# A fused decoder layer: bulk loads after the first stacks, stacks on two queues, first scores earlier, causal mask in 32-row blocks

### Which function is being tuned?

```python
x = layernorm(x + attention1(x))        # 16 query heads, 4 key heads, causal
x = layernorm(x + experts(x, tokens))   # the weights are the context ctx_2048
x = layernorm(x + ffn(x))               # attention 2 (16 heads, causal) modulates the gate

def attention1(x):
    q, k, v = x @ Wq.T + bq, x @ Wk.T + bk, x @ Wv.T + bv      # heads of 16
    q, k = rope(q), rope(k)
    att = softmax(where(causal, q @ k.T / 4, -inf))
    return (att @ v) @ Wo.T + bo

def experts(x, tokens):                 # each token goes to one of 4 experts by its id
    return where(expert_of(tokens) == e, (silu(x @ C[e].T) * (x @ C[e].T)) @ C[e], 0)
```

### What does the change do?

The causal mask's blocks shrink from 64 to 32 rows: seven mask rows in the stacks instead of three, and triangle matmuls with 32 rows of contraction and 32 output rows, each at its own place on the diagonal of the array. The token array `X`, the output bias and the token ids are loaded by SyncE after the second MAXT; the weights `wo1`, `wo2` and `a_in` are loaded after the first stacks. For the first half of the tokens the six stack copies of each PROJ are shared between the SyncE and ScalarE queues. Attention 1 has three part buffers, the third in `yT`. The first scores stand before the projections of the second half of the tokens. GpSimd adds the bias before it makes the expert masks.

```diff
-BLOCK = 64
+BLOCK = 32
@@ ORDER
-    PROJ 0 0 k 0; PROJ 0 0 q 0; PROJ 0 0 q 1; V 0 0; PROJ 0 1 k 0; PROJ 0 1 q 0; V 0 1; S 0 0 0; S 0 0 1;
-    S 0 0 2; S 0 0 3; MAXT 0 0; S 0 1 0; S 0 1 1; PROJ 0 1 q 1;
+    PROJ 0 0 k 0; PROJ 0 0 q 0; PROJ 0 0 q 1; V 0 0; S 0 0 0; S 0 0 1; S 0 0 2; S 0 0 3; MAXT 0 0; V 0 1;
+    PROJ 0 1 k 0; S 0 1 0; PROJ 0 1 q 0; S 0 1 1;
     # attention 1: the loop over groups
-    ST 0 0 0; ST 0 0 1; S 0 1 2; S 0 1 3; PV 0 0 0; S 0 2 0; MAXT 0 1; PV 0 0 1; EVAC 0 0 0; WOA; ST 0 0 2;
-    S 0 2 1; S 0 2 2; ST 0 0 3; TURN 0 0 0; PV 0 0 2; ST 0 1 0; PV 0 0 3; EVAC 0 0 1; SPLIT ctx 0;
+    ST 0 0 0; ST 0 0 1; PROJ 0 1 q 1; S 0 1 2; S 0 1 3; PV 0 0 0; MAXT 0 1; PV 0 0 1; EVAC 0 0 0; WOA; ST 0 0 2;
+    S 0 2 0; S 0 2 1; S 0 2 2; ST 0 0 3; TURN 0 0 0; PV 0 0 2; ST 0 1 0; PV 0 0 3; EVAC 0 0 1; SPLIT ctx 0;
@@
+def split_before(step):
+
+    n = NTH[step]
+    back = 3 if step[1] == 0 else 2 if n > ATTN1_PROJ + 2 else 3
+    return step_at("PROJ", n - back) if n > back else None
+
+def terms_of(step, queue):
+
+    if step[1] == 0 and step[2] == 0:
+        return range(queue, TERMS, 2)
+    return range(TERMS) if queue == SPQ else range(0)
@@
+        late_parts = over("yT", 0, "late_parts", [P, PARTS, HALF], BF16)
+        def parts_at(step):
+
+            n = NTH[step]
+            if n <= ATTN1_PROJ:
+                return late_parts if n % 3 == 0 else parts[:, n % 3 - 1]
+            return parts[:, (n - 1) % 2]
@@ sync, in the loop over steps
-                for term in range(TERMS):
+                for term in terms_of(step, SPQ):
@@
+                if step == ("MAXT", 0, 1):
+                    sp.dma_start(X[:], x_tok).then_inc(in_x, DMA_DONE)
+                    sp.dma_start(bo1_sb[:], bo1.partition_broadcast(P)).then_inc(in_x, DMA_DONE)
+                    sp.dma_start(ids[:], token_ids.partition_broadcast(P)).then_inc(in_ids, DMA_DONE)
@@ gpsimd, at V 0 1
-                    expert_masks()
                     pool.wait_ge(in_x, 2 * DMA_DONE)
                     for t in range(TILES):
                         ins = pool.tensor_tensor(X[:, t, :], X[:, t, :], bo1_sb[:], ALU.add)
                     ins.then_inc(bias_added, 1)
+                    expert_masks()
@@ scalar; the mask rows are loaded first, then
-            act.dma_start(ids[:], token_ids.partition_broadcast(P)) \
-                .then_inc(in_ids, DMA_DONE)
+            act.dma_start(wv1_sb[:], wv1).then_inc(in_v1, DMA_DONE)
+            act.dma_start(bv1_sb[:], bv1.partition_broadcast(P)).then_inc(in_v1, DMA_DONE)
+
+            for step in (("PROJ", 0, 0, "k", 0), ("PROJ", 0, 0, "q", 0), ("PROJ", 0, 0, "q", 1)):
+                _, _, u, w, m = step
+                act.wait_ge(split_done, NTH[step])
+                heads = rows_of(step) // HD
+                of, dst = (Q_PARTS, qs) if w == "q" else (K_PARTS, ks)
+                for term in terms_of(step, ACTQ):
+                    act.dma_start(dst[term:STACK:TERMS, u, P // HD * m:P // HD * m + heads, :],
+                                  parts_at(step)[0:rows_of(step), of[term], :]) \
+                        .then_inc(stacked[step], DMA_DONE)
+                if w == "k":
+                    act.dma_start(xT[:, :, HALF:TOKENS], x_feat[:, :, HALF:TOKENS]).then_inc(in_x2, DMA_DONE)
+
+            act.wait_ge(stacked["PROJ", 0, 0, "q", 1], TERMS * DMA_DONE)
             for dst, src in ((wo1_sb, wo1), (wo2_sb, wo2), (a_sb, a_in)):
                 act.dma_start(dst[:], src).then_inc(in_attn, DMA_DONE)
-            act.dma_start(X[:], x_tok).then_inc(in_x, DMA_DONE)
-            act.dma_start(bo1_sb[:], bo1.partition_broadcast(P)).then_inc(in_x, DMA_DONE)
@@ vector, in split
-                if n > 2:
-                    dve.wait_ge(stacked[step_at("PROJ", n - 2)], TERMS * DMA_DONE)
+                if split_before(step):
+                    dve.wait_ge(stacked[split_before(step)], TERMS * DMA_DONE)
@@ tensor, in mask_blocks
-                        ins = mm(heads[s, :, s], ident16[:, s], triangles[:], start=False, stop=True,
-                                 skip_group_check=True, tile_position=(0, at))
+                        ins = mm(heads[s, :, s], ident16[s, s], triangles[s], start=False, stop=True,
+                                 skip_group_check=True, tile_position=(at, at))
```

More of the change, by code:

```diff
@@ L184 @@
 NTH, RING_AT, TAIL = count_steps()
+ATTN1_PROJ = sum(s[:2] == ("PROJ", 0) for s in PLAN)
 def step_at(kind, n):
     return [s for s in PLAN if s[0] == kind][n - 1]
+def split_before(step):
+    n = NTH[step]
+    back = 3 if step[1] == 0 else 2 if n > ATTN1_PROJ + 2 else 3
+    return step_at("PROJ", n - back) if n > back else None
 def rows_of(step):
     return KV_HEADS * HD if step[1] == 0 and step[3] == "k" else P
+SPQ, ACTQ = 0, 1
+def terms_of(step, queue):
+    if step[1] == 0 and step[2] == 0:
+        return range(queue, TERMS, 2)
+    return range(TERMS) if queue == SPQ else range(0)
 def step_count(kind, a):
@@ L396, in stack @@
                 of, dst = (Q_PARTS, qs) if w == "q" else (K_PARTS, ks)
-                for term in range(TERMS):
+                for term in terms_of(step, SPQ):
                     sp.dma_start(dst[term:STACK:TERMS, u, P // HD * m:P // HD * m + heads, :],
-                                 parts[0:rows_of(step), n % 2, of[term], :]) \
+                                 parts_at(step)[0:rows_of(step), of[term], :]) \
                         .then_inc(stacked[step], DMA_DONE)
@@ L519, in _ @@
             act.dma_start(bq1_sb[:], bq1).then_inc(in_rope, DMA_DONE)
-            act.dma_start(wv1_sb[:], wv1).then_inc(in_v1, DMA_DONE)
-            act.dma_start(bv1_sb[:], bv1.partition_broadcast(P)).then_inc(in_v1, DMA_DONE)
-            act.dma_start(xT[:, :, HALF:TOKENS], x_feat[:, :, HALF:TOKENS]).then_inc(in_x2, DMA_DONE)
             words = "p u h (c n) -> p (u h c) n"
@@ L552, in _ @@
                     filled(act, step)
-                    act.wait_ge(stacked[step_at("PROJ", n - 2)], TERMS * DMA_DONE)
-                    act.activation(parts[:, n % 2, 0, :], slot_of(step)[:, 0:HALF],
+                    act.wait_ge(stacked[split_before(step)], TERMS * DMA_DONE)
+                    act.activation(parts_at(step)[:, 0, :], slot_of(step)[:, 0:HALF],
                                    ACT.Copy).then_inc(one_ready, 1)
@@ L572, in _ @@
                     filled(act, step)
+                    if n == 1:
+                        act.wait_ge(stacked["PROJ", 0, 1, "q", 1], TERMS * DMA_DONE)
                     if n > 2:
@@ L630, in split @@
                 rows = rows_of(step)
-                src, rest, part = slot_of(step)[0:rows, 0:HALF], full[0:rows, n % 2, :], parts[0:rows, n % 2]
+                src, rest, part = slot_of(step)[0:rows, 0:HALF], full[0:rows, n % 2, :], parts_at(step)[0:rows]
                 filled(dve, step)
```

### Where does the old version spend its time?

The page is one execution under the profiler, slowest core; times in us unless marked ns, Lnnn a source line. Parts: engine busy times, 40 slices in busy tenths (PEclk is TensorE's granted clock), DMA queues, the critical chain, the costliest instruction groups (busy, mean ns, idle before and its releaser), DMA issues.

```text
span 376.0 us, 6000 instructions
## 1 busy us (share of the span) xinstructions
PE 312.2 (83%) x2408; PEld 217.0 (58%) x2408; DVE 228.8 (61%) x401; ACT 106.7 (28%) x152; POOL 76.1 (20%) x77
## 2 busy tenths in 40 slices
PE   1920779899879859979995886999999999999991
PEld 0400454546435549878773543667766777778771
DVE  0706987767742468696679855575454755475335
ACT  0100002263646521312211142355487323111110
POOL 5049950000000053446106600000000000010001
PEclk9975657999998999989998588799999999999997
DMA  6992430360000000000253037204150000001001
GB/s 186 109 240 49 116 95 4 87 199 4 0 5 0 2 0 2 1 3 0 73 159 105 3 83 192 66 5 128 65 172 2 2 0 0 2 11 47 1 0 56
DMA packets 18516, 21.35 MB, mean 57 GB/s; under 512 B 4169, under 2 KB 15113, under 8 KB 18233
## 3 DMA queue, kind: packets, MB, share of 16 engines
q1 hardware_dynamic: 16112, 17.51, 16.4%
q10 hardware_dynamic: 2377, 3.46, 5.0%
HBM read 9.49 MB, written 1.05 MB: 28 GB/s over the span
## 4 chain that ended last, share of the span: by engine, by line
PE 55%; DVE 17%; issue 8%; DMA 8%; SPq 5%; POOL 3%; ACT 2%; POOLq 0%; DVEq 0%; ACTq 0%
PE slot L861 14%; PE attn_out L997 6%; PE slot L970 6%; PE slot L935 5%; PE slot L947 5%; SPq L398 4%; DMA ks<-parts 3%; DVE neg_max L696 3%; PE attn_out L861 3%; PE slot L896 3%; PE turned_ps L861 3%; PE turned_ps L1013 2%; DVE full L652 2%; POOL probs L511 2%; DMA xT<-x_feat 2%
## 5 line engine op out<-in xcount | busy, mean ns | idle before, releaser
L546 ACT ACTIVATE probs<-slot 128x1024 f32<-128x1024 f32 x64 | 47.9, 811 | 78.8 <-PE slot L947 78.7
L486 POOL TENSOR_TENSOR rstd<-shifted,minus_half 128x2 f32<-128x2 f32 (+1 forms) x10 | 7.8, 784 | 250.1 <-DVE shifted L670 250.1
L696 DVE TENSOR_REDUCE neg_max<-slot 128x4 f32<-128x1024 f32 x32 | 39.0, 1220 | 12.9 <-PE slot L947 12.3
L615 ACT ACTIVATE probs<-slot 128x512 f32<-128x512 f32 (+1 forms) x24 | 17.8, 740 | 89.5 <-PE slot L861 89.5
L935 PE MATMUL slot<-ks,qs 99*128 99x128 bf16 x384 | 32.4, 244 | 10.1 <-DVE full L652 3.2
L935 PEld LDWEIGHTS slot<-ks,qs 99*128 99x128 bf16 x384 | 26.9, 110 | 16.6 <-issue 4.2
L970 PE MATMUL slot<-qs,ks 102*128 102x128 bf16 (+1 forms) x240 | 27.9, 258 | 3.9 <-DMA qs<-max_parts 1.9
L812 DVE TENSOR_TENSOR probs<-probs,slot 128x512 f32<-128x512 f32 x16 | 11.0, 686 | 29.2 <-PE turned_ps L861 15.4
L997 PE MATMUL attn_out<-probs,v 128*32 128x128 f32 (+1 forms) x512 | 28.6, 355 | 0.0
L511 POOL TENSOR_TENSOR probs<-probs,masks 128x512 f32<-128x512 f32 x16 | 20.2, 1286 | 26.9 <-ACT probs L615 26.9
L861 PE MATMUL slot<-xh_h,w_l 128*128 128x512 f32 x64 | 25.3, 395 | 0.0
(11 more groups left out here) (152 smaller groups left out, 670.7 us busy)
## 6 DMA issues: line engine op xcount, KB each, us to landing
qs<-parts SPq DMA_DIRECT2D x48, 128.0 KB, 2.4
ks<-parts SPq DMA_DIRECT2D x24, 128.0 KB, 2.4
w_raw<-w_ffn SPq DMA_DIRECT2D x8, 384.0 KB, 4.8
X<-x_tok ACTq DMA_DIRECT2D x1, 1024.0 KB, 13.5
ctx_sb<-ctx_t SPq DMA_DIRECT2D x1, 1024.0 KB, 5.1
out<-X SPq DMA_DIRECT2D x4, 256.0 KB, 2.5
ks<-parts SPq DMA_DIRECT2D x12, 64.0 KB, 5.6
qs<-max_parts SPq DMA_DIRECT2D x48, 4.0 KB, 1.7
```

Source lines behind the costliest of these rows:

```text
L546: release(act.activation(probs[:, (n - 1) % BUFFERS, banks], slot_of(step)[:, banks], ACT.Exp, scale=SM_SCALE), step)
L615: act.activation(silu[:, n % 2, 0:width], slot_of(step)[:, 0:width], ACT.Silu) \
L696: ins = dve.tensor_reduce(neg_max[:, n % 2, HEADS + h:HEADS + h + GROUP], src[:, 0:2 * HALF].rearrange("p (c h k) -> p h c k", c=2, h=GROU ...
```

### How fast was the old version?

| what | value |
|---|---|
| median of 3 runs | 375.99 us (375.66 to 376.05) |
| profiled execution, its own time | 377.8 us |
| its span | 376.0 us |
| PE busy | 312.2 us (83%) |
| DVE busy | 228.8 us (61%) |
| ACT busy | 106.7 us (28%) |
| POOL busy | 76.1 us (20%) |
| mean granted clock of TensorE | 0.913 |

### What did the forecast say?

The prediction took a transfer queue to bound the first 50 us, then TensorE and VectorE alternating on the chain. Minus 12.5 us of lead plus 8 of stall, mask blocks zero, gave minus 4.5: 371.5 us, between 363.5 and 377.

### Faster or slower?

Slower: a run takes 1.9% more time than it did.

The changed kernel took 383.26 us (median of four runs, 381.99 to 384.46) against 376.02 us before (375.66 to 376.33), a ratio of 1.0192 with a 95% interval of 1.0156 to 1.0229. It is slower by 7.2 us, where 4.5 us less had been forecast. The profiled execution, with 381.99 us and a span of 380.2 us, is the fastest of the four, and the one profiled before, with 377.8 us, was slower than its median, so the two traces differ by 4.2 us of span and not by all 7.2.

A forecast was written before the change was run, and what follows sets the result against it.

The forecast's parts named there:

- 12.5 us of lead at the first turned scores: First 50 us: 11.7 us of idle VectorE time and about 1 us of issue saved, credited as minus 12.5 us.
- only moved: Second half's work, placed behind the first scores: taken as moved without added cost, so the idle time was credited.
- The stall at the first normalisation: Reciprocal root behind the late expert masks on GpSimd: VectorE stalls 10 us, queued scores hide perhaps 2, so plus 8 us.
- Each of its durations: GpSimd's late work: 6 us for the token load's landing, 6.11 for the bias addition, 22.2 for the expert masks.
- the sum of the forecast: Whole kernel: minus 12.5 plus 8, so minus 4.5 us, giving 371.5 us.
- The mask blocks: Eight small matmuls for four in each of 64 groups: plus 3 to minus 3 us, taken as zero.
- The context load behind the token load: At the context load's split: adds 3 us, in the strongest way to the other side.
- the pessimistic case: Whole kernel: normalisation stall costs all of 11 us, context load adds 3, small matmuls add 3, giving 380 us.

### Why was the prediction wrong?

**The main cause of the measured outcome is the moved step order.** The kernel became 7.2 us slower (383.26 against 376.02 us). With the order of before put back and all else of the change kept, it took 373.15 us on another chip, 1.0% less than the kernel before on that same chip; so the reordering costs about 2.9%, or 11 us, and the rest of the change gains about 1%. A pair on one chip that differs in nothing but the order (both with the token ids loaded early), 371.73 against 380.61 us, gives 2.0% by its ratios to before. How it acts was seen in the traces. The first scores do start at 28.15 us instead of 47.48, but TensorE stands idle for the 3.72 us ahead of them, while the query stacks land, and the second half's projections, which could fill such waits, come later, when VectorE has nothing else to do: it idles for 3.2 and 5.0 us ahead of two of the splits. With the key projection alone put back ahead of the first scores the kernel took 377.78 us, 0.6% over before instead of 1.9%.

**The step that failed: the forecast took 12.5 us of lead at the first turned scores for a lead of the whole kernel, and put the price of the moved projections at nothing, because they are "only moved".** The first turned scores did come 12.0 us earlier (51.42 against 63.45 us). But a step that comes earlier is not work done earlier: a query projection that had stood ahead of that point now stood behind it, and its 3.7 us on TensorE, with VectorE idle for 5.0 us, were still to come. At the fourth turned scores, the first behind which both orders have done the same steps, the changed kernel was 1.2 us late (78.36 against 77.15 us), and the lead was gone. With the order of before and all else changed, the first turned scores came at 51.34 us with that projection done, and the fourth at 67.02: 12.1 and 10.1 us ahead. So the size of the lead was right for the loads, the queues and the third buffer, and the price of the reordering, put at zero, was about 11 us there. VectorE did not lose its idle time either: over the first 80 us it ran 71 instructions in both kernels, for 48.1 us before and for 41.3 us after, so the 6.7 us that it saved once the masks no longer ran beside it, which the forecast did not count, became waiting too.

**TensorE's clock was left out of the sum.** From 20 to 40 us it was granted 0.50, its lower level of 1.2 GHz, in the changed kernel, though it was busy for 7.95 of the 10 us from 30 to 40; over 20 to 80 us the mean was 0.61 against 0.72 before, and 0.70 with the order put back. A projection of four matmuls took 3.7 us at that level and 1.98 us at the upper one (46.09 us, in a stretch granted 1.00), both within one run. Over whole executions the four of the changed kernel had a mean clock of 0.883 to 0.895, where the profiled one of before had 0.913. How much of the 11 us is the clock and how much the waits was not separated. The Trainium skill says in "TensorE: Matmul & The Clock Gate", in its part on the clock gate, that the gate passes K of every N pulses and that the two states to be seen are 4/8 and 8/8; the stretches of 0.50 and 1.00 agree.

**The stall at the first normalisation was right in kind and half as large as priced (4.86 us for 10).** The forecast had GpSimd free at 96 us and VectorE there at 86. Each of its durations held: 5.9 us for the landing (6 said), 5.5 for the bias (6.11), 21.8 for the masks (22.2). But the load was issued at 71.5 us instead of 62, since most of the lead was gone by then, so GpSimd was free at 105.7 and VectorE was there at 100.9. Both were late, VectorE by more, and the stall shrank. Read from the trace alone the stall looks like the main loss, 4.86 of the 7.0 us by which VectorE was late there; the runs say otherwise. Without the stall, with the masks early again, the kernel still took 1.3% more than before, and with the order put back there was no stall and the kernel took 1.0% less.

**With the old order the sum of the forecast, 4.5 us less, comes close to the 1.0% less (3.8 us) that was measured, but in part by luck.** The lead of 12.1 us was there, but what came back on the way was not the stall of 8 us: the root of the normalisation was ready at 99.7 us and VectorE came at 100.1, held up by the context load (2.85 us on ScalarE) and by TensorE's transposes (3.33 us).

**What moving the masks gives back to VectorE was left out.** In the kernel before, the masks ran from 23.48 us beside the splits. With the ids loaded early and the masks beside the splits again, the stall went, yet the kernel took 380.61 us, 1.3% over before, and its third turned scores came 4.3 us later than in the changed kernel: a subtraction of 64x512 took 1.40 us instead of 0.68 beside the masks. With the old order the same edit gave no gain (0.9930 against 0.9898). The wait of TensorE for the value bias, 5.62 us where there was none, was left out as well; the traces of all six kernels with the new loads have it, with 2.7 to 6.1 us, and its price was not measured.

**The mask blocks, taken as zero, came out at zero in time**, 1.0002 (0.9954 to 1.0050) when changed alone, though TensorE's time for them fell from 28.7 to 20.4 us.

**The context load behind the token load, named in the pessimistic case with 3 us,** was late (10.4 us to land instead of 5.1), but no wait for it shows in the changed kernel, where ScalarE came to it at 83.44. It shows where the head was faster: with the old order ScalarE waited 2.85 us for it.

### What carries over to other kernels?

Price a reordering at the first step behind which both orders have done the same work, not at the step that was moved up: here a lead of 12.0 us at the one was a delay of 1.2 us at the other. Before moving a step up, look at what its operands still wait for: the step that is displaced may be the one that fills the wait, and one projection left in place was worth 1.3% here. When a load moves later, follow the engine that uses it through its whole queue, and price the work that used to run beside it too, on both engines.

### What did the runs show of the hardware?

Some operations of VectorE with all operands in SBUF took two to eight times as long while GpSimd made the masks (0.68 against 1.40 us, 0.28 against 2.25), others beside the same masks no longer than alone (a 64x512 subtraction at 38.83 us took 0.68 us), and a reduction that reads PSUM did not change (1.21 us beside them). The timeline of VectorE in the kernel before, in which GpSimd is busy throughout:

```profile
32.29 2.48 DVE L652 TENSOR_TENSOR full<-full,parts 128x512 f32<-128x512 f32 x1
34.80 1.14 DVE L658 CAST parts<-full 128x512 bf16<-128x512 f32 x1
```

And the same two in the changed kernel, with GpSimd idle:

```profile
15.74 0.69 DVE L695 TENSOR_TENSOR full<-full,parts 128x512 f32<-128x512 f32 x1
16.47 0.43 DVE L701 CAST parts<-full 128x512 bf16<-128x512 f32 x1
```

The smallest operations show it best. With the old order the masks ran beside a 32x128 subtraction, for which 0.28 us is usual (44.68 us, GpSimd idle). GpSimd and VectorE:

```profile
86.06 2.13 POOL L502 TENSOR_TENSOR masks<-masks 128x1024 bf16<-128x1024 bf16 x1
86.09 2.25 DVE L757 TENSOR_TENSOR max_parts<-max_rest,max_parts 32x128 bf16<-32x128 f32 x1
```

It ended 0.15 us after the mask instruction that had started just ahead of it, so the added time is that of the other engine's instruction and not a share of its own. The Trainium skill states in "SBUF — State Buffer", under "SBUF: two separate sides", that the port pair shared by the two engines is an exclusive lock, and that for an operation of VectorE with two SBUF inputs against one of GpSimd that reads SBUF, whichever starts first has it for the whole instruction. These rows agree.

Eight triangle matmuls of 32 rows by 32 columns with 128 moving columns took 0.25 us on the chain at the full clock, about 31 ns each, where four of 128 rows by 64 columns with 256 took 0.34, 85 ns each. The total of the time did not follow.
